# Another PSUM bank for the third tile of an expert's second product, and two chunks of the first two tiles' sum left to the end

### What does this kernel compute?

```python
    packed = buf[:E * capacity].reshape(E, capacity, d)
    h = jax.nn.gelu(jnp.einsum('ecd,edf->ecf', packed, w1) + b1[:, None, :], approximate=False)
    expert_out = jnp.einsum('ecf,efd->ecd', h, w2) + b2[:, None, :]
    ...
    out = (gathered * w).reshape(tokens, k, d).sum(axis=1)
```

### What does the change do?

The third tile of the second product (t = 2) goes to bank 0, which belongs to the first product; tiles 3 and 4 go to banks 4 and 5. The waits follow: tile 2 waits for the Gelu of chunk 6, which reads banks 0 and 1 last; tiles 3 and 4 wait for tiles 0 and 1; and the first product of the next expert waits for tile 2 of this one. Tiles 0 and 1 first sum chunks 0 to 5 each, then chunks 6 and 7 each.

```diff
--- before.py
+++ after.py
@@ -838,6 +838,7 @@
 
 
         T_AFTER = [1, 3, 5]
+        Y_BANK = [4, 5, 0, 4, 5]
         T_GROUPS = [(6, [(0, 0, 4)]), (7, [(1, 0, 4)]), (6, [(0, 4, TS - 4), (1, 4, TS - 4)])]
 
         def turns(eng, depth, step, loop=True):
@@ -929,6 +930,7 @@
                     e, g, v = it - LM, it - LM + BEFORE, 1 - u
                     pe.wait_ge(w1_split, g + 1)
                     pe.wait_ge(tokT_ready, 3 * (g + 1))
+                    at_least(pe, y_ready, TS * (g - 1) + 3)
                     for c in range(KF):
 
                         at_least(pe, h_made, KF * g + c - 1)
@@ -951,7 +953,7 @@
                         for c in chunks:
                             if t == 0 or c == KF - 1:
                                 pe.wait_ge(h_split, KF * g + c + 1)
-                            out = bank[4 + t % 2][:, 0:D]
+                            out = bank[Y_BANK[t]][:, 0:D]
                             high, low = hT_high[:, c, s], hT_low[:, c, s]
                             pe.matmul(out, high, w2_high[:, v, c, :], start=(c == 0), stop=False)
                             pe.matmul(out, high, w2_low[:, v, c, :], start=False, stop=False)
@@ -961,12 +963,15 @@
 
                     at_least(pe, y_ready, TS * g)
                     for t in range(2):
-                        product(t, range(KF - 1))
+                        product(t, range(KF - 2))
                     for t in range(2):
-                        product(t, [KF - 1]).then_inc(y_psum, 1)
+                        product(t, range(KF - 2, KF)).then_inc(y_psum, 1)
                     for t in range(2, TS):
 
-                        at_least(pe, y_ready, TS * g + t - 1)
+                        if t == 2:
+                            pe.wait_ge(h_made, KF * g + KF - 1)
+                        else:
+                            pe.wait_ge(y_ready, TS * g + t - 2)
                         product(t, range(KF)).then_inc(y_psum, 1)
 
                 turns(pe, 1, step)
@@ -1055,7 +1060,7 @@
                         dve.wait_ge(b2w_ready, g + 1)
                         for t in range(TS):
                             dve.wait_ge(y_psum, TS * g + t + 1)
-                            dve.scalar_tensor_tensor(y[:, v, t, :], bank[4 + t % 2][:, 0:D], weight[:, v, t:t + 1], b2w[:, t, :],
+                            dve.scalar_tensor_tensor(y[:, v, t, :], bank[Y_BANK[t]][:, 0:D], weight[:, v, t:t + 1], b2w[:, t, :],
                                                      ALU.mult, ALU.add).then_inc(y_ready, 1)
                     if live(0):
                         placing(it, it + BEFORE, u, turn)
```

### What does the profiler show before the change?

How to read it: one execution, slowest core, us unless ns; L and a number is a source line. 1 busy time by engine, 2 the same in 40 slices (tenths; PEclk the granted TensorE clock), 3 DMA queues, 4 the chain that set the end, 5 groups by cost and what they waited for, 6 DMA issues and landing times. The chain is left out here.

```text
span 2216.9 us, 48126 instructions
## 1 busy us (share of the span) xinstructions
PE 1911.1 (86%) x19420; PEld 1689.4 (76%) x19420; DVE 1182.2 (53%) x2980; ACT 774.3 (35%) x1337; POOL 851.0 (38%) x670
## 2 busy tenths in 40 slices
PE   5888888639999999947988988988891999999998
PEld 4666666539999999945865865866771999999997
DVE  4777777624444444415366566566462544444443
ACT  2222222124455444412332322332221544455543
POOL 1223333446555566521111321321314456555564
PEclk9999999769999999977997997997985999999999
DMA  9400110134344444351000000000102454344442
GB/s 365 202 11 22 35 40 30 50 122 120 99 124 109 128 128 108 75 124 36 3 1 20 27 15 20 27 16 20 41 11 74 117 129 120 100 121 109 128 116 24
DMA packets 108536, 175.70 MB, mean 79 GB/s; under 512 B 13777, under 2 KB 89041, under 8 KB 106321
## 3 DMA queue, kind: packets, MB, share of 16 engines
q1 hardware_dynamic: 79184, 135.32, 18.4%
q0 software_dynamic: 29184, 38.03, 9.0%
HBM read 104.31 MB, written 69.01 MB: 78 GB/s over the span
## 5 line engine op out<-in xcount | busy, mean ns | idle before, releaser
L956 PE MATMUL psum<-f_e_w_high,f_e_hT_high 128*128 128x256 f32 x640 | 182.7, 285 | 8.1 <-DVE f_e_hT_low L1046 4.1
L956 PE MATMUL psum<-g_e_w_high,g_e_hT_high 128*128 128x256 f32 x640 | 182.6, 285 | 8.1 <-DVE g_e_hT_low L1046 4.1
L985 ACT ACTIVATE f_e_h<-psum,expert_b 128x640 f32<-128x640 f32 x128 | 101.9, 796 | 243.0 <-PE psum L943 243.0
L985 ACT ACTIVATE g_e_h<-psum,expert_b 128x640 f32<-128x640 f32 x128 | 101.9, 796 | 242.4 <-PE psum L943 242.4
L957 PE MATMUL psum<-f_e_w_low,f_e_hT_high 128*128 128x256 f32 x640 | 179.3, 280 | 0.0
L957 PE MATMUL psum<-g_e_w_low,g_e_hT_high 128*128 128x256 f32 x640 | 179.3, 280 | 0.0
L958 PE MATMUL psum<-f_e_w_high,f_e_hT_low 128*128 128x256 f32 x640 | 179.2, 280 | 0.0
L958 PE MATMUL psum<-g_e_w_high,g_e_hT_low 128*128 128x256 f32 x640 | 179.2, 280 | 0.0
L941 PE MATMUL psum<-g_e_tokT_high,g_e_w_high 128*128 128x320 f32 x512 | 163.3, 319 | 1.5 <-issue 1.5
L941 PE MATMUL psum<-f_e_tokT_high,f_e_w_high 128*128 128x320 f32 x512 | 163.1, 318 | 1.5 <-DVE f_e_tokT_low L1016 1.5
L943 PE MATMUL psum<-g_e_tokT_high,g_e_w_low 128*128 128x320 f32 x512 | 159.3, 311 | 0.0
(11 more groups left out here) (283 smaller groups left out, 5148.6 us busy)
## 6 DMA issues: line engine op xcount, KB each, us to landing
expert_w<-in_w SPq DMA_DIRECT2D x64, 1024.0 KB, 9.1
slots_dram<-a_zero SPq DMA_DIRECT2D x2, 10400.0 KB, 47.3
f_e_tok<-slots_dram SPq DMA_DIRECT2D x16, 650.0 KB, 10.3
g_e_tok<-slots_dram SPq DMA_DIRECT2D x16, 650.0 KB, 10.6
x_tokens_a<-in_x SPq DMA_DIRECT2D x4, 1024.0 KB, 10.5
x_middle<-x_tokens_a SPq DMA_DIRECT2D x8, 512.0 KB, 3.2
x_tokens_b<-x_middle SPq DMA_DIRECT2D x4, 1024.0 KB, 9.8
out<-x_tokens_b SPq DMA_DIRECT2D x8, 512.0 KB, 3.1
```

The costliest lines, as they stand in the source:

```text
L956: pe.matmul(out, high, w2_high[:, v, c, :], start=(c == 0), stop=False)
L985: act.activation(h[:, c % RING, :].rearrange("p (a b) -> p a b", a=2), psum[:, 2 * (c % 2):2 * (c % 2) + 2, 0:HALF], ACT.Gelu, bias=b1b[:, ...
```

### How fast was the old version?

| | |
|---|---|
| median of 3 runs | 2214.03 us (2209.29 to 2220.62) |
| the profiled execution's own time | 2218.76 us |
| its span | 2216.9 us |
| TensorE matmuls (PE) busy | 1911.1 us, 86% |
| VectorE (DVE) busy | 1182.2 us, 53% |
| ScalarE (ACT) busy | 774.3 us, 35% |
| GpSimd (POOL) busy | 851.0 us, 38% |

### What happened to the run time?

Faster: a run takes 1.5% less time than it did.

The kernel with the change took 2185.55 us (median of 4 runs, 2177.82 to 2192.88) beside 2217.32 us before (4 runs): a ratio of 0.9848 with a 95% interval of 0.9819 to 0.9877, 32 us less. The forecast was 2181 us, between 2172 and 2192. The profiled execution itself took 2179.42 us, its span 2177.5 us against 2216.9.

A forecast was written before the change was run, and what follows sets the result against it. The prediction took TensorE to bound the kernel in the two expert stages. Removing two pauses, 0.53 and 0.49 us, saves 1.02 us an expert, 33 us over 32 experts: 2214 - 33 = 2181 us, between 2172 and 2192.

The forecast's parts named there:

- the wait for the low part of chunk 6: Second product, behind 18 matmuls: TensorE waits for VectorE's low part of chunk 6, losing 0.53 us an expert.
- the third tile's wait for VectorE to empty the bank of tile 0: After tile 1: 0.50 us between starts instead of 0.117, plus 0.11 for the slow step behind, losing 0.49 us.
- TensorE's pauses lie on the path: Both expert stages: TensorE sets their end, so all of the 33 us saved shortens the kernel.
- The size of a pause, read from starts: Two pauses in each expert, priced from matmul starts: together 1.02 us an expert, 33 us over 32 experts.
- chunks 6 and 7 are ready in time: After the change, VectorE has both at 745.56, a microsecond before TensorE asks for them at 746.6.
- the new waits cost nothing: Third tile's bank emptied before the last chunk; fourth's taken out 2.8 us after asked; next expert waits on tile 5.6 us back.
- The way to a slower time: Never-pausing TensorE put at 1.2 GHz: three 30 us stretches add 45 us, giving 2226 us; slower by over 0.5% given 0.03.

### Why was the prediction right?

**The main cause.** The kernel became 32 us faster because TensorE, which sets the pace of both expert stages, lost its two pauses in each of the 32 experts: the wait for the low part of chunk 6, and the third tile's wait for VectorE to empty the bank of tile 0. From the first matmul of an expert's second product to the first matmul behind that product it took 15.17 us before and 14.09 us after; 1.08 us times 32 is 34.7 us, inside the interval of the measured gain (27 to 40 us). The number of matmuls and the granted clock (1.00 in every full window inside the stages) did not change, and in the waits of TensorE the 64 entries of 0.2 to 0.3 us for the low part of a chunk and for the takeout of a tile are gone.

**That TensorE's pauses lie on the path: right, and measured.** With the wait for chunk 6 in the kernel before made a wait for chunk 7, the first pause grew by 0.71 us between starts, the period of an expert by 0.73 us, and the kernel took 1.0136 (1.0100 to 1.0171) of the time. So no other engine sets the period: in 30 us of such a stage VectorE is busy 14.31 us, ScalarE 14.98 and GpSimd, which the prediction left out, 16.79.

**The size of a pause, read from starts: right, a little low.** The prediction gave 0.53 us for the wait for chunk 6 and 0.49 us for the wait in front of the third tile, together 1.02 us; the second product lost 1.08. With only the third tile moved to bank 0, and one chunk left to the end as before, the second product took 0.51 us less and the kernel 0.9939 (0.9915 to 0.9962) of the time. The missing 0.06 us have two sources in the starts of the kernel before. In 8 of the 32 experts the second wait left 0.58 to 0.62 us between starts instead of 0.50, which makes the mean of the second pause 0.51 us and is worth 0.02. And after a pause some tiles of 24 matmuls ran 2.85 instead of 2.82 us, worth 0.04 an expert. The prediction calls the matmuls that start 0.117 us apart those of the first product; they are those of the second, where both pauses lie, and its sum rests on the right ones. The first product's, of 320 columns, start 0.147 us apart.

The slow start behind a pause is part of its price and easy to leave out. These are the weights loads (PEld) of the kernel before around its first pause; their matmuls start at 744.34, 744.88 and 745.11:

```profile
744.23 0.19 PEld L958 LDWEIGHTS psum<-f_e_w_high,f_e_hT_low 128*128 128x128 f32 x1
744.88 0.19 PEld L956 LDWEIGHTS psum<-f_e_w_high,f_e_hT_high 128*128 128x128 f32 x1 [0.46 <-DVE f_e_hT_low L1046]
744.99 0.19 PEld L957 LDWEIGHTS psum<-f_e_w_low,f_e_hT_high 128*128 128x128 f32 x1
```

In the running stream a weights load begins 0.11 or 0.12 us ahead of its matmul; the load behind a pause begins together with its matmul, and the next matmul comes 0.22 or 0.23 us later instead of 0.12. The idle column shows 0.26 us for a pause that costs 0.53. The Trainium skill says on its page "TensorE: Matmul & The Clock Gate", section "Step-by-step: what each phase is for", that weights loads are pulled ahead of matmuls in flight, if the row groups do not conflict or the load goes to the background weight buffer, so that the next weights load while this matmul runs. With that the trace agrees in the running stream, by the 0.12 us. That the 0.11 us behind a pause are lost because the load could not be ahead fits both, but no run tried it apart.

**That chunks 6 and 7 are ready in time, and that the new waits cost nothing: right.** The prediction had the chunks a microsecond early; in the trace after they were ready at 706.11 us and asked for at 707.12. The rest of an expert, in which the new wait of the next expert's first product lies, took 15.14 us before and after.

**What the prediction did not see.** It named two pauses and a change of two halves, which reads as one half for each pause. The halves are not separate. Leaving two chunks instead of one to the end also puts six matmuls of tile 1, not three, between the end of tile 0 and the third tile, and gives VectorE 0.35 us more to empty the bank. With two chunks left to the end and the banks as before, 0.89 of the 1.08 us an expert were gone (kernel at 0.9887, interval 0.9841 to 0.9933): the distance in front of the third tile fell from 0.50 to mostly 0.15 us. The move of the third tile to bank 0 alone took 0.51. On top of the two chunks the other bank is worth about 0.2 us an expert (14.28 against 14.09 us for the second product), 6 us in all, and with three chunks left to the end it is worth nothing: without any other bank that kernel had 14.08 us in every expert and 0.9841 (0.9804 to 0.9878) of the time, the same as the full change (0.9848). The prediction's sum came out right because the two halves together take both pauses whole.

**The way to a slower time, a clock at its lower level under an engine that never pauses, did not happen.** Full windows inside the expert stages after the change show TensorE busy 30.00 of 30.00 us at a granted clock of 1.00.

### What carries over to other kernels?

Price a stall of TensorE from the starts of the matmuls around it, the slow one behind it included: here that gave twice what the idle column said, and a window can read 100% busy while a stall remains. When a tile waits for its bank to be emptied, first count how much other work stands between the end of the tile that filled the bank and the tile that wants it; a different order of the same matmuls (here three chunks of two sums left to the end) can buy as much as another bank and needs no new waits. Two halves of a change that both shorten the same pause do not add up (here 0.89 and 0.51 us alone, 1.08 together), so each must be run alone before it is credited.

### What did the runs show of the hardware that was not expected?

In the second product TensorE ran at one of two paces. In the two kernels without these pauses the tiles of 24 matmuls took 2.82 us (117.3 ns a matmul) in 29 and 30 of the 32 experts; in the others, the last expert of each stage and once the first of the second stage, they ran at the slower pace, 2.85 us (118.7 ns), from the first matmul on. In the kernels with pauses both paces are common, and inside a second product the pace changed only at a pause; with only the third tile moved to bank 0, the 30 second products fell into two groups, 14.61 us (20 of them) and 14.74 or 14.75 us (10). The granted clock was 1.00 in every window of these stages. Which pace follows a pause, and why, was not tried; it is worth up to 0.14 us an expert here.

The faster pace, 117.3 ns, may be set beside a figure for a matmul without its weights load. The Trainium skill has 262 cycles for 256 columns on its page "TensorE: Matmul & The Clock Gate", section "Back-to-back issue gap", for the isolated gap between matmuls at 2.4 GHz, by our estimate 109 ns. These float32 products have a weights load for each matmul, and for them the measured 117.3 ns decide. Whether the loads or the data type make the difference was not tried.
